# A hybrid two-layer model on eight cores: order of the feed-forward queues, ends of the attentions, place of the linear fold

## The chip, the cores and the metric

One Trainium2 chip; the program runs on all 8 cores. Each core has one sequence of the batch and, in the grouped linear stage, its own group of weights; the cores don't talk to each other. The time is device microseconds of the slowest core. On a core, TensorE, VectorE, ScalarE, GpSimd (POOL) and the DMA queue of SyncE (SP) each run their own list of instructions in order and meet at semaphores.

## The reference, cut to what matters

Each line adds a block of the layer-normed x (8 x 512 x 128, float32) to x:

```
x += patch_attn(norm(x))      # 16 heads of 8, softmax inside patches of 128
x += ffn(norm(x))             # product keys and an MLP
x += wide_attn(norm(x))       # 16 heads of 64, scores * 1/(64*64*16), 512 keys
x += ffn(norm(x))             # the same weights again
x += attn1(norm(x))           # 16 heads of 8, all 512 keys
x += ((norm(x) @ W1.T + b1) @ W2.T + b2)
x += attn2(norm(x))           # 16 heads of 8, all 512 keys
x += ((norm(x) @ W1.T + b1) @ W2.T + b2)   # the same weights again

ffn(h): q = h @ Wq; sim = q . keys (2 sides, 4 heads, 64 keys); top 8 of each side;
        top 8 of the 64 sums -> 8 experts of 512 for each head, softmax of their scores;
        sum over them of silu(h . down_embed[e]) * weight * up_embed[e]
        + silu(h @ Wg + bg) * (h @ Wu + bu) @ Wd + bd
```

## The kernel before, in words

A core holds its x as 4 tiles of 128 tokens by 128 features in SBUF. The eight blocks are eight stages, emitted by hand as one list for each engine: patch, ffn0, wide, ffn1, attn1, lin0, attn2, lin1. A stage begins when x is complete (x_ready). Each begins with the norm (class Norms): statistics on VectorE, the root of the variance on POOL (L784), xn on VectorE (L789), then transposes of xn on TensorE and a copy to SBUF. keep_clock_up (L752) multiplies the identity matrix by itself to fill TensorE; its output isn't used. PSUM has eight banks of 128 x 512 floats, and each stage gives them out by hand.

narrow_attention is patch (local: 8 steps of two heads) and attn1 and attn2 (16 steps of one head in 4 units of 128 queries). q and k are split into two float32r parts and spread by a matmul with a constant matrix (spread_group, L562) into rows of 32 for each head, four heads a group. For each step TensorE makes scores for the maxima (L613, L614), VectorE reduces them (L474, L478) and transposes the result (L485), and SP's queue writes it by four DMAs (L347) into a spare row of q, so that the second scores (L620, L621) come out with their maximum taken off; ScalarE makes exponentials of them (L419, L422). Maxima run LEAD = 3 steps ahead. The values of a finished group of heads are weighed on TensorE (L670, L673) in the steps of the next group, into one bank, which ScalarE copies out (outT, L434) before the next group can use it. The last steps have no maxima left beside them.

product_key_ffn keeps, for each tile, all 512 gate values of a head: exponentials of the sums of pairs (pair_scores L963) on ScalarE, and the mask of the best eight on VectorE (gates, L1068). turn_gates transposes them on TensorE by products with a diagonal matrix that also divides by the sum (L1163, and L1168 for the last chunk of columns); expert_products (L1083) multiplies with the hidden values, expert_output (L1180) goes through up_embed into the bank that already holds the MLP's part (L1174), and add_out (L1089) adds it to x. chunk_hidden (L1094) makes the MLP's hidden values. The tile's operations stand in a written order in each queue.

wide_attention splits the weights of q, k and v into two parts at its start: the first by ScalarE (L1549, L1554), the second by VectorE (L1618) and, for v, by POOL (L1503). Pairs of heads go through projections (L1686), maxima (L1699, L1583), exponent scores (L1723), exponentials, weighing (L1740) and sums.

linear_ffn has no activation between its two products, so the weights W2 W1 and the bias are folded into one matrix and one row (LinearWeights), by matmuls at the start of lin0, and used again in lin1.

## Time and profile before

| | |
|---|---|
| median of 3 runs | 465.85 us (464.24 to 481.1) |
| profiled execution | 465.01 us |
| its span, slowest core | 463.2 us (cores 459.6 to 463.2) |
| mean granted clock of a core | 0.888 to 0.904 |

Stages of the slowest core, from a table of windows (lengths, busy times in us, granted clock as a share of full speed):

| stage | from : to | TensorE | VectorE | ScalarE | POOL | clock |
|---|---|---|---|---|---|---|
| patch | 0 : 54 | 37.63 | 20.88 | 19.54 | 14.98 | 0.72 |
| ffn0 | 54 : 105 | 42.74 | 40.38 | 28.13 | 2.30 | 0.97 |
| wide | 105 : 246 | 132.63 | 85.22 | 53.42 | 61.22 | 0.95 |
| ffn1 | 246 : 296 | 42.88 | 40.18 | 25.97 | 2.28 | 0.93 |
| attn1 | 296 : 372 | 68.78 | 49.41 | 44.71 | 2.40 | 0.84 |
| lin0 | 372 : 379 | 4.28 | 3.75 | 1.47 | 2.29 | 1.00 |
| attn2 | 379 : 454 | 68.36 | 49.75 | 44.59 | 2.40 | 0.86 |
| lin1 | 454 : 463 | 4.21 | 2.65 | 0.60 | 2.28 | 0.77 |

A stage starts only when x is complete, so stages can be read one by one. A busy TensorE isn't one at its peak: a matmul that runs at half clock, or whose neighbour holds it up, counts as busy. Idle time of an engine is shown in brackets before the instruction that ended it, with the instruction that it waited for; that one is the last by the profile and not always the true one.

### The profile page before, as it was taken

To read this page: it belongs to the slowest core of one execution; us is meant where nothing else is said; L and a number is where in the kernel's file an instruction comes from. 1 tells how busy PE (TensorE), PEld (TensorE's weight loads), DVE (VectorE), ACT (ScalarE), POOL (GpSimd) and SP (SyncE) were. 2 spreads that over 40 slices of the span, in tenths; PEclk is the share of its full clock that TensorE was granted. 3 is DMA by queue.
4 is the path that set the end of the run, shared out by engine and by line. 5 is a ranking of instruction groups with operands and counts; after the bars stand their busy time and mean duration, and the time that the engine had idled before them with its cause. 6 is when DMAs were issued, how large, how long until landed. Compare 5 with 4: busy or idle time off the path is not lost.

```text
span 463.2 us, 6349 instructions; the slowest of 8 cores (459.6 to 463.2 us)
## 1 busy us (share of the span) xinstructions
PE 401.5 (87%) x2212; PEld 223.6 (48%) x2212; DVE 292.2 (63%) x680; ACT 218.4 (47%) x354; POOL 90.1 (19%) x94
## 2 busy tenths in 40 slices
PE   5776787987989999999998888999988979998894
PEld 2455443983444444445474388754323355442332
DVE  3541469785767676675205979568787255888623
ACT  2443356543264444432303566146677415667740
POOL 6600010002266445466201000010000021000001
PEclk8955899998899999999979979985699999569998
DMA  5500160000000000000003000000000000000000
GB/s 118 115 3 3 26 157 0 2 0 0 2 1 2 0 1 0 3 0 2 1 0 66 16 1 1 0 0 2 2 2 1 1 0 1 2 1 2 2 1 23
DMA packets 15392, 6.52 MB, mean 14 GB/s; under 512 B 10208, under 2 KB 14752, under 8 KB 15360
## 3 DMA queue, kind: packets, MB, share of 16 engines
q1 hardware_dynamic: 14688, 4.66, 4.6%
q0 software_dynamic: 672, 1.45, 1.7%
q8 instruction: 18, 0.29, 0.2%
q14 instruction: 14, 0.11, 0.1%
HBM read 5.71 MB, written 0.26 MB: 13 GB/s over the span
## 4 chain that ended last, share of the span: by engine, by line
PE 64%; DVE 21%; issue 6%; ACT 4%; POOL 2%; DMA 1%; SPq 0%; DVEq 0%; ACTq 0%; POOLq 0%
PE banks L614 9%; PE banks L673 7%; PE banks L1723 7%; PE banks L1740 5%; PE banks L1163 4%; PE banks L562 3%; PE banks L1174 3%; DVE attn_rowmax L478 3%; PE banks L621 2%; PE banks L1686 2%; DVE wide_rowmax L1583 2%; DVE ffn_pair L963 2%; DVE wide_rsum L1598 2%; DVE ffn_top L1043 2%; POOL norm_rstd L784 2%
## 5 line engine op out<-in xcount | busy, mean ns | idle before, releaser
L478 DVE TENSOR_REDUCE attn_rowmax<-banks 128x1 fp32r<-128x512 f32 x128 | 80.4, 675 | 17.3 <-PE banks L614 17.3
L422 ACT ACTIVATE attn_probs<-banks 128x1024 f32<-128x1024 f32 (+1 forms) x68 | 64.7, 975 | 28.5 <-PE banks L621 27.6
L614 PE MATMUL banks<-attn_k_rows,attn_q_rows 64*128 64x512 f32 x128 | 60.8, 572 | 6.4 <-DVE attn_rowmax L478 6.3
L784 POOL TENSOR_TENSOR norm_rstd<-norm_var_eps,power 128x4 f32<-128x4 f32 x8 | 9.1, 1141 | 292.0 <-DVE norm_var_eps L777 292.0
L621 PE MATMUL banks<-attn_q_rows,attn_k_rows 64*128 64x512 f32 x128 | 55.7, 535 | 0.5 <-DMA attn_q_rows<-attn_maxT 0.5
L1545 ACT ACTIVATE wide_probs<-banks 128x512 f32<-128x512 f32 x64 | 34.7, 595 | 42.9 <-PE banks L1723 42.9
L614 PEld LDWEIGHTS banks<-attn_k_rows,attn_q_rows 64*128 64x128 f32 x128 | 27.7, 235 | 48.1 <-DVE attn_rowmax L478 24.4
L1583 DVE TENSOR_REDUCE wide_rowmax<-banks 128x2 f32<-128x1024 f32 x32 | 38.8, 1211 | 15.1 <-PE banks L1699 14.7
L673 PE MATMUL banks<-attn_probs,spread_v_one 128*32 128x512 f32 x256 | 35.0, 631 | 3.0 <-ACT attn_outT L434 3.0
L1521 POOL TENSOR_TENSOR wide_part_sums<-wide_part_sums,wide_probs 128x512 f32<-128x512 f32 x28 | 35.3, 1280 | 9.6 <-ACT wide_probs L1545 9.6
L1740 PE MATMUL banks<-wide_probs,wide_v 128*64 128x512 f32 x128 | 34.8, 630 | 0.0
L621 PEld LDWEIGHTS banks<-attn_q_rows,attn_k_rows 64*128 64x128 f32 x128 | 26.3, 225 | 6.3 <-issue 3.7
L1518 POOL TENSOR_TENSOR wide_part_sums<-wide_probs 128x512 f32<-128x512 f32 x16 | 20.1, 1281 | 43.5 <-ACT wide_probs L1545 43.5
L1598 DVE RECIPROCAL wide_rsum<-banks 128x256 f32<-128x256 f32 x14 | 24.3, 1739 | 3.4 <-PE banks L1754 3.4
L1008 ACT ACTIVATE ffn_gate<-ffn_pair,ffn_neg_best 128x512 f32<-128x512 f32 x32 | 20.4, 708 | 7.8 <-PE banks L1168 7.8
L1163 PE MATMUL banks<-ffn_diag,ffn_gate 128*128 128x128 f32 x192 | 23.0, 277 | 0.0
L752 PE MATMUL banks<-ident 128*128 128x512 f32 x36 | 19.6, 657 | 3.4 <-POOL ident L1878 1.5
L1163 PEld LDWEIGHTS banks<-ffn_diag,ffn_gate 128*128 128x128 f32 x192 | 22.1, 192 | 0.2
L1068 DVE SCALAR_TENSOR_TENSOR ffn_gate<-ffn_pair,ffn_best,ffn_gate 128x512 f32<-128x512 f32 x32 | 21.9, 740 | 0.0
L963 DVE TENSOR_TENSOR ffn_pair<-ffn_sim 128x2048 f32<-128x2048 f32 x8 | 18.3, 2284 | 0.0
L1174 PE MATMUL banks<-ffn_w_wd,ffn_mlp_hidden 128*128 128x128 f32 x64 | 12.2, 380 | 5.8 <-DVE ffn_mlp_hidden L1094 5.8
L474 DVE TENSOR_REDUCE patch_rowmax<-banks 128x4 fp32r<-128x512 f32 x16 | 10.7, 672 | 10.1 <-PE banks L613 10.1
(256 smaller groups left out, 690.4 us busy)
## 6 DMA issues: line engine op xcount, KB each, us to landing
attn_q_rows<-attn_maxT SPq DMA_DIRECT2D x128, 0.5 KB
patch_q_rows<-patch_maxT SPq DMA_DIRECT2D x32, 1.0 KB
wide_w_q_whole<-in_L_attn_b_kernel_dram SPq DMA_DIRECT2D x1, 512.0 KB, 5.0
wide_w_k_whole<-in_L_attn_b_kernel_dram SPq DMA_DIRECT2D x1, 512.0 KB, 7.4
wide_w_v_whole<-in_L_attn_b_kernel_dram SPq DMA_DIRECT2D x1, 512.0 KB, 8.9
wide_w_wo<-in_L_attn_b_WO_dram SPq DMA_DIRECT2D x2, 256.0 KB, 6.3
lin_w_w<-in_L_ffn_W_dram SPq DMA_DIRECT2D x2, 256.0 KB, 3.8
x<-in_L_attn_a_x_dram SPq DMA_DIRECT2D x1, 256.0 KB, 3.3
```

The lines of the kernel that those rows point to most:

```text
L422: act.activation(probs[:, slot, SEQ * unit:SEQ * (unit + units)], bank, ACT.Exp, scale=D ** -0.5).then_inc(exp_done, units)
L478: dve.tensor_reduce(rowmax[:, step % 2, u:u + 1], bank, AX.X, ALU.max).then_inc(max_done, 1)
L614: return pe.matmul(bank, q[:, tile(unit)], k, start=True, stop=True)
L621: return pe.matmul(bank, k[:, tile(unit)], q, start=True, stop=True)
L673: last = pe.matmul(pv_banks[group][32 * j:32 * (j + 1), :], lhs, probs[:, slot, SEQ * kt:SEQ * (kt + 1)], start=(kt == 0), stop=(kt == TIL ...
L1163: pe.matmul(ps_gate[b][:, P * c:P * (c + 1)], gate[:, b, h, P * c:P * (c + 1)], diag[:, b, h, :], start=(h == 0 and c == 0), stop=False)
L1521: last = pool.tensor_tensor(part, part, p[:, kt, :], ALU.add)
L1545: act.activation(probs[:, pair % 2, h, kt, :], ps_exp[h], ACT.Exp, scale=SCALE).then_inc(exp_done, 1)
L1583: dve.tensor_reduce(rowmax[:, pair % 2, :, t], ps_max.rearrange("p (h k) -> p h k", h=2), AX.X, ALU.max).then_inc(max_done, 1)
L1598: dve.reciprocal(rsum[:, columns], ps_sums[:, columns]).then_inc(rsum_done, tiles.stop - tiles.start)
L1723: last = pe.matmul(ps_exp[h], left, right, start=(n == 0), stop=(n == 3))
L1740: last = pe.matmul(pv_bank(pair)[rows(h), :], v[:, kt, D * head:D * (head + 1)], probs[:, pair % 2, h, kt, :], start=(kt == 0), stop=(kt = ...
```

## The change

- **Narrow attention.** Step 0's first three score units (patch: the whole step) come before the spreads of group 1, and those of group 2 together after step 1. q of group 0 is spread into another bank, so that maxima don't wait for its second copy. ScalarE copies outT ahead of a step's exponentials. In the last three steps of attn1 and attn2 the weighing stands between the second and the third score unit.
- **Linear fold.** attn1 turns, folds and copies the linear weights and bias, in place of fillers; lin0 folds nothing. linear_ffn works in two halves with banks of their own, and writes the output in two DMAs.
- **Product keys.** On VectorE the last two MLP chunks come before the third tile's pair scores, the first expert product after the last tile's pair scores, the third expert product between the second and third head of the last gates; on TensorE expert output 2 comes before the last chunk of the last turn.
- **Wide weights.** ffn0 splits them: ScalarE all first parts, VectorE the second parts of q and k at the end. POOL's second part of v stands before three memsets.
- **Wide maxima.** For pair 0 the scores of odd tiles go to the banks of the exponent scores, so two pairs of banks take turns; q and k of pair 0 go to other banks, and TensorE's order follows.

```diff
@@ narrow_attention
+            if linear is not None:
+                linear.turn_on_scalar(act, ps_max[0])
...
+            if linear is not None:
+                linear.fold_on_scalar(act, ps_max[0])
             act.wait_ge(spread.minus_done, 1)
...
             for step in range(STEPS):
+                if out_group_at(step) is not None:
+                    act.wait_ge(pv_step, TILES * (out_group_at(step) + 1))
+                    act.activation(outT[:, out_group_at(step), :], ps_pv, ACT.Copy).then_inc(outT_done, 1)
                 for unit in range(0, UNITS, 2):
...
-                    if out_group_at(step) is not None and not unit:
...
+            if linear is not None:
+                linear.turn_on_tensor(pe, ps_max[0], ident)
+                pe.wait_ge(w_ready, 1)
+                linear.bias_on_tensor(pe, ps_max[2])
+            else:
+                keep_clock_up(pe, ps_max[0], ident, 2)
...
-            keep_clock_up(pe, ps_max[0], ident, 1)
+            if linear is not None:
+                linear.fold_on_tensor(pe, ps_max[0])
+            else:
+                keep_clock_up(pe, ps_max[0], ident, 1)
...
-            spread_group("k", 1)
-            spread_group("q", 1)
...
+                if step == 0 and linear is not None:
+                    pe.wait_ge(linear.fold_done, 2)
                 if step == 0:
                     pe.wait_ge(first_q_done, 1)
-                    pe.wait_ge(copy_done, copied("k", 0) if local else copied("q", 0))
+                    pe.wait_ge(copy_done, copied("k", 0))
...
-                    score_units(step, None, range(UNITS))
+                    score_units(step, None, range(3))
                 if step == 0:
-                    pe.wait_ge(b_done["q"], 1)
+                    spread_group("k", 1)
+                    spread_group("q", 1)
+                if not local:
+                    score_units(step, None, range(3, UNITS))
+                if step == 1:
                     spread_group("k", 2)
-                elif step == 1:
-                    pe.wait_ge(b_done["k"], 1)
+                    pe.wait_ge(copy_done, copied("q", 0) if not local else copied("k", 1))
+                    pe.wait_ge(first_q_done, 1)
                     spread_group("q", 2)
...
+                last_units = range(2, UNITS) if max_step is None and not local else range(0)
                 if local:
                     score_pairs(max_step, step)
                 else:
-                    score_units(max_step, step, range(UNITS))
+                    score_units(max_step, step, range(UNITS - len(last_units)))
                 if step >= PER_GROUP:
                     for kt in kts:
                         weigh_values(step // PER_GROUP - 1, kt)
+                score_units(None, step, last_units)
@@ product_key_ffn
             exponentials(2)
+            if wide is not None:
+                wide.first_parts(act, "qk")
             diagonals(2)
             exponentials(3)
             diagonals(3)
+            if wide is not None:
+                wide.first_parts(act, "v")
...
             top_pairs(2)
-            pair_scores(dve, 2)
             chunk_hidden(2)
             chunk_hidden(3)
+            pair_scores(dve, 2)
             gates(0)
             gates(1)
-            expert_products(0)
             top_pairs(3)
             pair_scores(dve, 3)
+            expert_products(0)
             expert_products(1)
             gates(2)
             add_out(0)
             add_out(1)
-            gates(3)
-            expert_products(2)
+            gates(3, expert_products)
+            if wide is not None:
+                wide.second_part(dve, "q")
             expert_products(3)
+            if wide is not None:
+                wide.second_part(dve, "k")
...
+                    if products is not None and h == 2:
+                        products(n - 1)
...
+                if output is not None:
+                    output(n - 1)
                 c = CH - 1
                 pe.wait_ge(gate_done, n + 1)
...
-            turn_gates(3)
-            expert_output(2)
+            turn_gates(3, expert_output)
@@ linear_ffn
-                sp.wait_ge(x_ready, TILES * (s.index + 1))
-                sp.dma_start(out_dram, x[:]).then_inc(stored, 16)
-                sp.wait_ge(stored, 16)
+                for half in range(2):
+                    tiles = slice(2 * half, 2 * (half + 1))
+                    sp.wait_ge(x_ready, TILES * s.index + 2 * (half + 1))
+                    sp.dma_start(out_dram[:, tiles, :], x[:, tiles, :]).then_inc(stored, 16)
+                sp.wait_ge(stored, 32)
@@ wide_attention
-        first_banks = {("q", 0): ps_exp[0], ("k", 0): ps_exp[1], ("q", 1): ps_proj["k"], ("k", 1): ps_pv}
+        first_banks = {("q", 0): ps_pv, ("k", 0): ps_sums, ("q", 1): ps_proj["k"], ("k", 1): ps_pv}
...
+        def max_pair(pair, t):
+            return t % 2 if pair == 0 else 0
...
-                elif t:
+                elif t and pair:
                     pe.wait_ge(max_done, TILES * pair + t)
+                elif t >= 2:
+                    pe.wait_ge(max_done, t - 1)
...
             scores_for_max(0, 0)
+            scores_for_max(0, 1)
             projection("q", 1)
-            scores_for_max(0, 1)
+            scores_for_max(0, 2)
+            pe.wait_ge(b_done["q"], 1)
             projection("k", 1)
-            scores_for_max(0, 2)
-            pe.wait_ge(w_a_done, 3)
+            scores_for_max(0, 3)
+            pe.wait_ge(weights.a_done, 3)
             values(0)
-            scores_for_max(0, 3)
             values(1)
```

## Rows read from the trace of the kernel before

**Rows 1.** Page, part 2: granted clock in 40 equal slices, tenths of full speed.

```profile
PEclk8955899998899999999979979985699999569998
```

**Rows 2.** Timeline of patch: start us, us, engine, line, operation, count, idle before and releaser.

```profile
17.80 1.29 DVE L474 TENSOR_REDUCE patch_rowmax<-banks 128x4 fp32r<-128x512 f32 x2 [1.88 <-PE banks L613]
...
25.46 0.20 DVE L485 STREAM_TRANSPOSE patch_maxT<-patch_rowmax 128x32 f32<-128x32 f32 x1
...
29.06 0.44 PE L613 MATMUL banks<-patch_k_rows,patch_q_rows 32*128 32x128 f32 x1 [1.14 <-ACT patch_q_rows L394]
...
36.25 0.20 DVE L485 STREAM_TRANSPOSE patch_maxT<-patch_rowmax 128x32 f32<-128x32 f32 x1
...
37.38 1.08 PE L670 MATMUL banks<-patch_probs,spread_v_one 128*32 128x128 f32 x16 [1.80 <-ACT patch_outT L434]
...
41.49 1.11 PE L620 MATMUL banks<-patch_q_rows,patch_k_rows 32*128 32x128 f32 x8
...
44.38 1.08 PE L670 MATMUL banks<-patch_probs,spread_v_one 128*32 128x128 f32 x16 [1.78 <-ACT patch_outT L434]
```

**Rows 3.** Timeline of the two product-key stages, TensorE and VectorE.

```profile
88.39 0.69 DVE L1083 TENSOR_TENSOR ffn_expert_hidden<-banks,ffn_expert_silu 128x512 f32<-128x512 f32 x1 [2.47 <-PE banks L1168]
...
93.61 0.68 DVE L1083 TENSOR_TENSOR ffn_expert_hidden<-banks,ffn_expert_silu 128x512 f32<-128x512 f32 x1
...
268.34 6.77 PE L1174 MATMUL banks<-ffn_w_wd,ffn_mlp_hidden 128*128 128x128 f32 x32 [2.90 <-DVE ffn_mlp_hidden L1094]
...
278.80 0.69 DVE L1083 TENSOR_TENSOR ffn_expert_hidden<-banks,ffn_expert_silu 128x512 f32<-128x512 f32 x1 [3.77 <-PE banks L1168]
...
293.18 2.16 PE L1180 MATMUL banks<-ffn_w_up,ffn_expert_hidden 128*128 128x128 f32 x16
```

**Rows 4.** Root on POOL: its timeline row in wide, all eight by line; wide maxima, timeline.

```profile
106.59 1.97 POOL L784 TENSOR_TENSOR norm_rstd<-norm_var_eps,power 128x4 f32<-128x4 f32 x1 [46.37 <-DVE norm_var_eps L777]
...
L784 POOL TENSOR_TENSOR norm_rstd<-norm_var_eps,power x8: 1017/1024/1966, 5.6 to 454.9; 128x4 f32<-128x4 f32 x8
...
119.66 1.23 DVE L1583 TENSOR_REDUCE wide_rowmax<-banks 128x2 f32<-128x1024 f32 x1 [0.97 <-PE banks L1699]
...
121.60 1.23 DVE L1583 TENSOR_REDUCE wide_rowmax<-banks 128x2 f32<-128x1024 f32 x1 [0.71 <-PE banks L1699]
```

**Rows 5.** Timeline of attn1: q's rows, maxima, a weighing, the last scores.

```profile
304.16 0.75 DVE L466 TENSOR_SCALAR attn_q_rows<-banks,spread_mask 128x512 fp32r<-128x512 f32 x1 [0.85 <-PE banks L562]
...
306.86 1.29 DVE L478 TENSOR_REDUCE attn_rowmax<-banks 128x1 fp32r<-128x512 f32 x2 [1.95 <-PE banks L614]
...
344.49 0.69 DVE L478 TENSOR_REDUCE attn_rowmax<-banks 128x1 fp32r<-128x512 f32 x1 [0.93 <-PE banks L614]
...
347.26 0.69 DVE L478 TENSOR_REDUCE attn_rowmax<-banks 128x1 fp32r<-128x512 f32 x1 [0.20 <-PE banks L614]
...
354.71 1.06 PE L673 MATMUL banks<-attn_probs,spread_v_one 128*32 128x512 f32 x8 [0.65 <-ACT attn_outT L434]
...
360.54 1.42 PE L621 MATMUL banks<-attn_q_rows,attn_k_rows 64*128 64x512 f32 x4
```

**Rows 6.** Timeline of attn1, TensorE: the same weighing at half and at full clock.

```profile
329.91 1.93 PE L673 MATMUL banks<-attn_probs,spread_v_one 128*32 128x512 f32 x8
...
345.67 1.06 PE L673 MATMUL banks<-attn_probs,spread_v_one 128*32 128x512 f32 x8
```

**Rows 7.** Timeline of lin0 and lin1, POOL and VectorE; the output's DMA (KB, us to landing).

```profile
376.11 1.26 POOL L1301 TENSOR_TENSOR x<-x,lin_w_folded_bias 128x512 f32<-128x512 f32 x1 [1.68 <-DVE lin_w_folded_bias L1262]
...
377.94 0.75 DVE L1321 TENSOR_TENSOR x<-x,banks 128x256 f32<-128x256 f32 x2 [1.98 <-PE banks L1342]
...
457.14 1.26 POOL L1301 TENSOR_TENSOR x<-x,lin_w_folded_bias 128x512 f32<-128x512 f32 x1 [1.23 <-DVE lin_xn L789]
...
459.68 0.75 DVE L1321 TENSOR_TENSOR x<-x,banks 128x256 f32<-128x256 f32 x2 [2.62 <-PE banks L1342]
...
out_dram<-x SPq DMA_DIRECT2D x1, 256.0 KB, 2.3
```

More of the change, by code:

```diff
@@ L216, in scalar_part, with narrow_attention @@
                                    ACT.Copy).then_inc(self.matrix_done, 1)
-def narrow_attention(program, stage, weights, spread, local, start=None, prefetch=None):
+def narrow_attention(program, stage, weights, spread, local, start=None, prefetch=None, linear=None):
     D, MAX_ROW, v_one = Spread.D, Spread.MAX_ROW, spread.v_one
@@ L1305, in _ @@
         def _(act):
-            if fold:
-                weights.scalar_part(act, fold_banks)
-            act.wait_ge(xnT_full, 1)
-            act.activation(xnT[:], ps_xnT, ACT.Copy).then_inc(xnT_done, 1)
+            for half in range(2):
+                act.wait_ge(xnT_full, half + 1)
+                act.activation(xnT[:, half], ps_xnT[half][:, 0:2 * P], ACT.Copy).then_inc(xnT_done, 1)
         @s.vector
@@ L1553, in _ @@
             first_part("k", 0)
-            act.activation(parts["v"][:, 0], weights.whole["v"][:], ACT.Copy).then_inc(w_a_done, 1)
             first_part("q", 1)
@@ L1614, in _ @@
             norms.vector_part(dve)
-            for n in range(2):
-                dve.wait_ge(w_a_done, n + 1)
-                first, second = (parts["qk"[n]][:, j] for j in range(2))
-                dve.tensor_tensor(second, weights.whole["qk"[n]][:], first.bitcast(F32), ALU.subtract)\
-                    .then_inc(w_b_done, 1)
-                if n == 0:
-                    norms.apply(dve, xn, xn_done)
+            norms.apply(dve, xn, xn_done)
             dve.wait_ge(xa_done, 1)
@@ L1944, in build @@
         product_key_ffn(program, "ffn1", ffn_weights, load_later=load_last)
-        narrow_attention(program, "attn1", attn1_weights, spread, False)
-        linear_ffn(program, "lin0", linear_weights, fold=True)
+        narrow_attention(program, "attn1", attn1_weights, spread, False, linear=linear_weights)
+        linear_ffn(program, "lin0", linear_weights)
         narrow_attention(program, "attn2", attn2_weights, spread, False)
```

128 lines of the change are left out of this document (66 added, 62 removed).

## The prediction

> **What bounds the kernel now.** I read the page first: a span of 463.2 us, eight stages one after the other, and a strip of the granted clock that stands at half speed in long stretches (5 is 1.2 GHz, 9 and above nearly 2.4) [rows 1]. TensorE is at the end of most waits, but its busy share says little, since a matmul that is slowed by the clock counts as busy too. So I cut the span into its stages and read each stage's timeline for the places where an engine with work left stands idle, and asked what ended the wait. Five kinds of wait come out, and the change touches each of them.
>
> In the local attention (patch) the weighing of values of steps 4 and 6 waits 1.80 and 1.78 us for ScalarE's copy of an earlier group's result [rows 2], because that copy stands behind the step's exponential. In both product-key stages VectorE, which has work left, waits for turned gates, 2.47 and 3.77 us [rows 3]. In the wide attention the first pair's maxima come with holes of 0.97 and 0.71 us [rows 4], since one pair of banks is filled and read in turn. In the plain attentions the first maximum comes 2 us after the first rows of q are there, and at steps 8 and 12 a copy is waited for [rows 5]. In the linear stages the final addition waits for one product over all four tiles [rows 7].
>
> **The change part by part.** All sums are made against the profiled execution, 465.01 us (its span of 463.2 and 1.8 around it); the median of the three runs is 465.85.
>
> *Patch.* Step 0's scores go ahead of the spreads of k and q for group 1. First maxima then start about 0.8 earlier than 17.80: the four spread matmuls were between. Everything behind is paced by the maxima's trip through a DMA: the transposed maxima of step 2 are there at 25.66 and the step's scores start at 29.06, 3.4 us later [rows 2] (the row names a copy by ScalarE that was done by then; I take it to be the DMA); so 0.75 is carried on. Then the copy goes ahead of the exponential. At step 4 weighing would start when that step's scores end, 1.8 us sooner; step 6's scores (41.49) then come up against their own maxima, transposed at 36.45 and usable 3.4 later, at 39.85, so 1.6 of it is kept; at step 6 the next 1.78 is gained whole. Sum: 0.75 + 1.6 + 1.75 = 4.1. The bounds are 2.5, if the DMA queue (four issues a step) is late, and 5, if the clock comes back sooner.
>
> *Product-key stages.* Two MLP chunks move ahead of the third tile's pair scores, so the hidden products are ready 2 us sooner, and TensorE, which waited 2.90 for them [rows 3], starts them sooner. VectorE pays about 0.3, as the last chunk isn't out of TensorE when it asks. The first expert product moves behind the last tile's top pairs and pair scores, the work that in the old order stood between the first product (88.39, 0.69 long) and the second (93.61) [rows 3]: 4.5 us of own work take the place of the wait. The turned gates, 2 us sooner too, are there by then even if a part of TensorE's turn runs at half clock. VectorE gains 2.47 - 0.3 = 2.2 and 3.77 - 0.3 = 3.5.
>
> The end gets worse. Product 2 is put between heads 1 and 2 of the last gates: VectorE issues it 0.6 us in front of two masks that TensorE waits for. And output 2 is put ahead of the last chunk of the turn: it is half of the sixteen matmuls of 2.16 us [rows 3]. Before, it ran beside product 3 and cost nothing; now it stands on the path with 0.9. The tail is 1.5 longer. In ffn0 the two second parts of the wide weights come into this tail as well: the one for q lies under output 2 and the last chunk, the one for k under output 3, and I charge 0.1. Net: ffn0 -0.6, ffn1 -2.0. The bounds of each tail's cost are 0 and 2.5.
>
> *Wide.* VectorE's split of q no longer runs beside POOL's root, which took 1.97 us here, against a median of 1.02 over the eight stages [rows 4]; xn waits for it, so I take 0.95. ScalarE's three first parts go into ffn0, where it waits for VectorE anyway. For pair 0 the maxima use two pairs of banks in turn; VectorE's holes of 0.97 and 0.71 vanish, but TensorE must still do two value products, wait for a copy and fill before it turns the maxima, so I count 1.3 of 1.68 (bounds 0 and 1.7). Two waits are new to TensorE's queue there: projection k of pair 1 waits for q's second part, values 0 for k's; both end before the scores ahead of them do. The value weights' second part on POOL comes before three memsets, whose first reader is a DMA more than 10 us later: nothing. Sum: -2.25.
>
> *Plain attentions.* Scores of step 0 now need q of kind 0 and k alone. The first maxima can start when q_rows are written (304.91) and the value products are through, about 305.75 against 306.86 [rows 5]: 1.1 sooner. In attn1 the linear fold replaces filler matmuls; its bias product stands in front of the transposes of xn for about 0.25, and its fold replaces a filler of the same length. Step 0's scores, and all of TensorE's queue behind them, now wait for the folded weights too; these are two small copies that need only the fold, and come before ScalarE's copy of k's rows. Groups 2 of k and q, now spread together after step 1, take what they took apart. So -0.85 in attn1, -1.1 in attn2. At step 8 VectorE's hole of 0.93 goes to the 0.20 of other steps, and at step 12 the 0.65 of TensorE goes [rows 5]. The copy's wait now stands ahead of the step's exponentials on ScalarE, but they wait for the same weighing, and for scores that come later: none is late. That is 0.7 + 0.65 in each stage. In the last three steps the weighing is put between scores 1 and 2, which now have something to cover their wait for banks; the last quartet took 1.42 [rows 5]; of this I take 0.4 in each stage (bounds -0.5 and +1). Sum: attn1 -2.6, attn2 -2.85.
>
> *Linear stages.* POOL adds the bias as soon as xn is there: 1.23 us after its root in lin1, 1.68 in lin0 [rows 7], so 0.45 sooner in lin0. The first half's product comes out before that addition is done, so it becomes the bound: lin0 376.11 - 0.45 + 1.26 = 376.92 against 377.94, lin1 457.14 + 1.26 = 458.40 against 459.68. With a semaphore's 0.1 that is -0.9 and -1.2. The output goes out in two DMAs, the last 0.75 after the first addition begins, as before, with 128 KB where 256 KB took 2.3 [rows 7]; I count no gain from the smaller one.
>
> Sum: 4.1 + 0.6 + 2.25 + 2.0 + 2.6 + 0.9 + 2.85 + 1.2 = 16.5, so 465.0 - 16.5 = **448.5 us**.
>
> **The rivals.** *The maxima's DMAs are late instead.* They take 3.4 us from transpose to scores [rows 2]. If that is the true pace of all three attentions, patch keeps 2.5 of 4.1, and the starts of attn1 and attn2 (0.85 and 1.1) are given back: 3.5 less, 452. For it: step 2's row shows that the scores begin just then. Against it: at steps 8 and 12 it is the copy that ends the wait, not a DMA.
>
> *The two output DMAs run one after the other.* One of 256 KB took 2.3 us [rows 7]. If most of that is a cost of each DMA, and the second waits for it, the end comes up to 2.3 later: 450.8. Against it: the maxima's transfers, four a step, are issued closer together than the 3.4 us that they take [rows 2].
>
> By the Trainium skill, "DMA: Bandwidth & Descriptors", section "Anatomy of one DMA", each DMA has a fixed cost of about 2.0 us, which speaks against cutting one in two. The output's row agrees in size; by an estimate from that page alone, paid in turn, the time would be 450.5, and paid side by side it would be the forecast.
>
> *The product-key tails eat their gain.* If product 2 must wait for its turned gates inside the last gates, masks and TensorE wait for each other, and the tail is 3 longer rather than 1.5; with a further 1 for second parts that show: 4 less, 452.5. For it: the end of this stage is a relay of two engines. Against it: the turn of tile 2 ends 0.5 before VectorE asks, by my sum.
>
> *A stretch at half clock disappears.* Work stands closer now. Where the clock is half, eight weighing matmuls take 1.93, at full clock 1.06 [rows 6]. If one attention keeps the full clock, its two spreads in the loop, its first weighing and its start give about 4: 444.5. For it: attn1's clock fell behind a sparse stretch. Against it: VectorE still sets the pace there, and leaves TensorE sparse.
>
> *Slower: the clock stays at half through the weighing.* It returned in both plain attentions only after the first weighings. The price: a weighing is 0.87 longer at half clock [rows 6], and a step, by estimate, 1.1 with its scores. With 8 more steps in each of the two stages that is 17.6 us, over the gain of 16.5: 466.1. It is slower than before from the point at which 15 such steps run at half clock. Against it: the density of these steps doesn't change.
>
> *The change doesn't do what it says* can hardly be: it is order in queues written out by hand.
>
> **How the numbers follow.** My forecast has 0.57 (own range 445 to 452), the late maxima 0.15, the output DMAs 0.05, the tails 0.10, the clock gained 0.10, the clock lost 0.03. The range has to leave out no more than 0.2: from 444 to 456, where the upper end adds the late maxima and the tails to the forecast (3.5 and 4). A change of 2% (about 9.3 us) is what a measurement of this kernel can tell from none; the border is 456.5. Faster by more needs over half of the sum, and comes in all cases but the last unless losing rivals meet with the low ends of the unknowns: 0.87. Within: 0.10. Slower: 0.03.
>
> **What would show it.** The weighing of steps 4 and 6 of patch starts without a wait for L434's copy; exponentials of that stage's step 6 follow their DMA. VectorE has no wait ahead of the expert products, but one inside the last gates, and the last chunk of the turn has output 2 ahead of it. The root in wide takes 1.0. The first plain maximum comes about 10 us after the stage begins rather than 11, steps 8 and 12 look like others, and the linear additions start behind POOL's. The prediction is wrong if patch gains under 2 or if a product-key stage gets longer, and wrong in sign if the strip of the clock stays low beyond the first weighings.

## The result, and the profile after

The changed kernel takes 451.58 us (median of ten runs, 451.28 to 475.99) and its profiled execution 452.58 us, with a span of 450.7 us on core 0 (cores 445.8 to 450.7). Runs in which the cores of one die were held to a lower clock, six of the ten of the kernel before among them, are left out of every comparison, and so are two cores held like that in t2_tensor. The ratio of the rest is **0.971, 95% interval 0.9695 to 0.9728**, which is 13.4 us off the 465.0 of the kernel before. I had forecast 16.5 less and 448.5 us, with 444 to 456 as the range.

The root on POOL begins every stage, so the distances between its eight starts are the stages' lengths. Medians over the eight cores of one execution, us:

| | patch | ffn0 | wide | ffn1 | attn1 | lin0 | attn2 | lin1 |
|---|---|---|---|---|---|---|---|---|
| before | 51.80 | 49.30 | 140.44 | 49.55 | 76.42 | 6.64 | 74.87 | 8.21 |
| after | 48.29 | 50.07 | 137.30 | 47.45 | 73.93 | 5.75 | 72.86 | 6.88 |
| difference | -3.5 | +0.8 | -3.1 | -2.1 | -2.5 | -0.9 | -2.0 | -1.3 |
| forecast | -4.1 | -0.6 | -2.25 | -2.0 | -2.6 | -0.9 | -2.85 | -1.2 |

ffn0 has the wrong sign, and the two plain attentions fall short. Each row below answers to the group of before that is named. The strip of the granted clock [rows 1], from the page of the changed kernel:

```profile
PEclk8855899999999999999978999985599999559999
```

The 8 in the 11th slice (the start of wide) and the 7 in the 24th (ffn1) of before are both 9 here; the 7 in the 21st, at the end of wide, stays. Timeline of patch [rows 2] in the changed kernel:

```profile
18.38 1.29 DVE L480 TENSOR_REDUCE patch_rowmax<-banks 128x4 fp32r<-128x512 f32 x2 [1.05 <-PE banks L626]
...
37.14 0.20 DVE L491 STREAM_TRANSPOSE patch_maxT<-patch_rowmax 128x32 f32<-128x32 f32 x1
...
36.40 1.08 PE L683 MATMUL banks<-patch_probs,spread_v_one 128*32 128x128 f32 x16
...
40.52 1.11 PE L633 MATMUL banks<-patch_q_rows,patch_k_rows 32*128 32x128 f32 x8
41.56 1.08 PE L683 MATMUL banks<-patch_probs,spread_v_one 128*32 128x128 f32 x16
```

Neither weighing (36.40, 41.56) has a wait in front any more. The first maximum at 18.38 isn't sooner than the 17.80 of before, as the core shown here had 6.8 us of half clock at its start and the one of before 3.4; on the cores with 3.4 us it comes 11.4 to 11.6 after the stage's root, against 12.2 to 12.6 before. Timeline of ffn0 (first three rows) and ffn1 [rows 3]:

```profile
81.30 2.92 PE L1191 MATMUL banks<-ffn_diag,ffn_gate 128*128 128x128 f32 x24 [2.03 <-ACT ffn_diag L1033]
...
89.14 1.28 DVE L1108 TENSOR_TENSOR ffn_expert_hidden<-banks,ffn_expert_silu 128x512 f32<-128x512 f32 x2
...
97.14 1.61 PE L1191 MATMUL banks<-ffn_diag,ffn_gate 128*128 128x128 f32 x12 [0.30 <-DVE ffn_gate L1093]
...
262.02 3.84 PE L1204 MATMUL banks<-ffn_w_wd,ffn_mlp_hidden 128*128 128x128 f32 x32 [0.91 <-DVE ffn_mlp_hidden L1119]
267.89 2.92 PE L1191 MATMUL banks<-ffn_diag,ffn_gate 128*128 128x128 f32 x24 [2.03 <-ACT ffn_diag L1033]
...
284.89 1.06 PE L1210 MATMUL banks<-ffn_w_up,ffn_expert_hidden 128*128 128x128 f32 x8
285.78 1.06 PE L1198 MATMUL banks<-ffn_diag,ffn_gate 128*128 128x128 f32 x8
...
286.93 0.69 DVE L1108 TENSOR_TENSOR ffn_expert_hidden<-banks,ffn_expert_silu 128x512 f32<-128x512 f32 x1 [2.47 <-PE banks L1198]
```

VectorE's wait ahead of the expert products is gone, as forecast; but TensorE's 2.90 for hidden products became 0.91, and a wait of 2.03 for ScalarE's diagonals took the rest. At the end output 2 stands ahead of the last chunk, and VectorE waits 2.47 for that chunk; inside the last gates, where I had expected its wait, it has none. The product-key stage that gets longer, ffn0, is one of the signs that I had named for being wrong. Root by line, and wide's first maxima by timeline [rows 4]:

```profile
L803 POOL TENSOR_TENSOR norm_rstd<-norm_var_eps,power x8: 1017/1020/1036, 5.6 to 443.8; 128x4 f32<-128x4 f32 x8
...
111.14 1.23 DVE L1622 TENSOR_REDUCE wide_rowmax<-banks 128x2 f32<-128x1024 f32 x1 [0.65 <-PE banks L1737]
...
112.88 3.48 DVE L1622 TENSOR_REDUCE wide_rowmax<-banks 128x2 f32<-128x1024 f32 x3
```

No root takes over 1.04, and the maxima have no holes. attn1, VectorE and TensorE [rows 5, 6]; this stage's root starts at 290.51:

```profile
299.37 3.24 DVE L484 TENSOR_REDUCE attn_rowmax<-banks 128x1 fp32r<-128x512 f32 x5 [0.83 <-PE banks L627]
...
306.28 0.69 DVE L484 TENSOR_REDUCE attn_rowmax<-banks 128x1 fp32r<-128x512 f32 x1 [1.79 <-PE banks L627]
...
337.72 0.49 PE L627 MATMUL banks<-attn_k_rows,attn_q_rows 64*128 64x512 f32 x1 [0.38 <-DVE attn_rowmax L484]
```

The first maximum comes 8.86 after the root, against 9.85 before. Then there is a hole of 1.79 where before had 0.93. The linear stages and the output [rows 7]:

```profile
367.38 1.27 POOL L1337 TENSOR_TENSOR x<-x,lin_w_folded_bias 128x512 f32<-128x512 f32 x1 [1.23 <-DVE lin_xn L808]
...
368.79 0.75 DVE L1354 TENSOR_TENSOR x<-x,banks 128x256 f32<-128x256 f32 x2 [1.48 <-POOL x L1337]
...
out_dram<-x SPq DMA_DIRECT2D x2, 128.0 KB, 1.9
```

**Same work, two clocks.** A stage's length differs from core to core, and the granted clock shows why. Two windows of before, over the MLP's output products just ahead of the first turns of ffn0, cores 0 and 7 (columns: length, busy time of the five engines with counts, clock, DMA):

```profile
79.00:84.00 5.00, 3.41 (x30) 3.41 (x31) 4.89 (x16) 5.00 (x11) 0.00 (x0) 1.00 0.00 0
...
79.00:84.00 5.00, 4.76 (x28) 4.76 (x29) 4.86 (x18) 5.00 (x12) 0.00 (x0) 0.66 0.00 0
```

Core 7, on which my sum was made, had a stretch at half clock there, and its products took 5.47 us, where core 0's took 3.84. On core 0, at full clock, the wait that I had read as 2.47 [rows 3] is 1.10:

```profile
88.38 0.69 DVE L1083 TENSOR_TENSOR ffn_expert_hidden<-banks,ffn_expert_silu 128x512 f32<-128x512 f32 x1 [1.10 <-PE banks L1168]
```

So I compare cores with the same pattern of half clock:

| stage, its half clock | before | after |
|---|---|---|
| ffn0, none | 48.61 to 48.63 (4 cores) | 49.38 to 49.41 (3) |
| ffn0, 3.4 us | 49.96 to 49.97 (4) | 50.07 to 50.08 (4) |
| wide, 10.2 us at its end alone | 140.79 to 140.90 (3) | 138.85 to 138.92 (2) |
| ffn1, 6.8 / 3.4 / none | 49.6 (5) / 48.2 to 48.3 (3) / - | - / - / 47.45 (8) |
| attn1, 20.5 us | 75.40 to 75.53 (3) | 73.04 to 73.61 (4) |
| attn1, 23.9 us | 76.39 to 76.57 (5) | 74.24 to 74.61 (4) |
| attn2, 20.5 us | 74.76 to 75.30 (6) | 72.50 to 72.94 (7) |

### The profile page after: what moved, and what is told of

Read it like the earlier page. It is cut to its first block, busy times and chain, and to the rows that moved or that the text cites. A ratio compares the mean times of both kernels' runs of the same rounds, so it can differ in the third digit from the quotient of the medians.

```text
span 450.7 us, 6357 instructions; the slowest of 8 cores (445.8 to 450.7 us)
## 1 busy us (share of the span) xinstructions
PE 396.5 (88%) x2210; PEld 219.6 (49%) x2210; DVE 292.0 (65%) x680; ACT 219.8 (49%) x356; POOL 89.2 (20%) x94
## 4 chain that ended last, share of the span: by engine, by line
PE 64%; DVE 21%; issue 7%; ACT 4%; POOL 2%; DMA 1%; POOLq 1%; SPq 0%; DVEq 0%; ACTq 0%
PE banks L627 9%; PE banks L686 7%; PE banks L1761 7%; PE banks L1778 5%; PE banks L576 4%; PE banks L1191 3%; DVE attn_rowmax L484 3%; DVE wide_rowmax L1622 2%; DVE ffn_pair L982 2%; PE banks L634 2%; PE banks L1833 2%; DVE wide_rsum L1637 2%; PE banks L705 2%; DVE ffn_gate L1093 2%; PE banks L1721 2%
## 5 line engine op out<-in xcount | busy, mean ns | idle before, releaser
L627 PE MATMUL banks<-attn_k_rows,attn_q_rows 64*128 64x512 f32 x128 | 59.6, 565 | 6.7 <-DVE attn_rowmax L484 6.6
L1622 DVE TENSOR_REDUCE wide_rowmax<-banks 128x2 f32<-128x1024 f32 x32 | 38.6, 1211 | 13.0 <-PE banks L1737 12.6
L1761 PE MATMUL banks<-wide_q_a,wide_k_a 64*128 64x512 f32 x64 | 16.0, 495 | 0.2
```

What stands on the lines that cost most here:

```text
L627: return pe.matmul(bank, q[:, tile(unit)], k, start=True, stop=True)
L1622: dve.tensor_reduce(rowmax[:, pair % 2, :, t], ps_max_pairs[max_pair(pair, t)].rearrange("p (h k) -> p h k", h=2), AX.X, ALU.max).then_inc ...
L1761: last = pe.matmul(ps_exp[h], left, right, start=(n == 0), stop=(n == 3))
```

## The experiments

All edits but one are made to the changed kernel; stage lengths are medians over the cores, or those of cores with the same half clock where that is said.

**1. The ends of the product-key stages.** t1_tail puts both back:

```diff
-            gates(3, expert_products)
+            gates(3)
+            expert_products(2)
...
-            turn_gates(3, expert_output)
+            turn_gates(3)
+            expert_output(2)
             expert_output(3)
```

> The changed kernel with the ends of both product-key stages as before (third expert product after the last gates, expert output 2 after the whole last turn); the rest of the change stays. Theory A, the new end costs what my sum charged, 1.5 us in each stage: from the first mask of the third tile's gates to the next root ffn1 goes from 13.56 back to 12.08 us and the stage from 47.45 to 46.0; ffn0 gets 1.2 to 1.5 shorter (the two second parts of the wide weights stay in its end); the whole 2.7 to 3 us under the changed kernel, a ratio to the kernel before of about 0.965. Rival B, the end is longer only because of the second parts: ffn1 stays at 47.45, ffn0 too, ratio 0.971. Rival C, the old end brings back a wait that lets the granted clock fall in ffn1: over 47.45.

ffn1 45.98 on all cores, ffn0 48.0 at full clock: 1.47 and 1.4 shorter. A holds for both stages. For the whole I had expected a ratio of about 0.965; it is 0.9693 (0.9643 to 0.9743): the median core gains 2.0 us on the changed kernel (445.4 against 447.4), the slowest only 0.5. The slowest core of the profiled execution (449.2) had 33.8 us of half clock at the end of patch, where the changed kernel's slowest had 27.3, and it ran on into ffn0: patch took 0.9 more, and ffn0, with two stretches, 1.4 more than at full clock. Both had the 10.2 us at the end of wide. TensorE's end of ffn1 in that run:

```profile
281.68 2.84 PE L1192 MATMUL banks<-ffn_diag,ffn_gate 128*128 128x128 f32 x24
284.36 1.06 PE L1199 MATMUL banks<-ffn_diag,ffn_gate 128*128 128x128 f32 x8
285.25 2.16 PE L1211 MATMUL banks<-ffn_w_up,ffn_expert_hidden 128*128 128x128 f32 x16
```

It is busy without a gap; every instruction put in front of the last chunk is on the path. t2_tensor takes only TensorE's lines of that diff, t3_vector only VectorE's:

> The changed kernel with TensorE's end as before (expert output 2 after the last chunk of the last turn), but VectorE's third expert product still between the second and third head of the last gates. If output 2 ahead of the last chunk is what costs (0.9 of the 1.5 us in my sum), ffn1 is 46.5; if it is the two masks that TensorE gets 0.6 us later, ffn1 is 46.9 or more.

> The counterpart: VectorE's end as before (third expert product after the last gates), TensorE's expert output 2 still ahead of the last chunk of the turn, so that the chunk waits for a product that comes after the gates. If the masks were what cost, ffn1 is 46.9; if output 2 is on the path, it is no shorter than 47.45, since the output now also starts later.

t2_tensor's ffn1 is 46.56 on six cores, 0.90 less, just what I had charged output 2; t3_vector's is 47.20, 0.25 less, where I expected 46.9 or nothing. The other 0.3 comes only with both.

**2. The order ahead of the third gates.** t4_head undoes it alone, d2_pk undoes it with the ends:

```diff
             top_pairs(2)
+            pair_scores(dve, 2)
             chunk_hidden(2)
             chunk_hidden(3)
-            pair_scores(dve, 2)
             gates(0)
             gates(1)
+            expert_products(0)
             top_pairs(3)
             pair_scores(dve, 3)
-            expert_products(0)
```

> The changed kernel with VectorE's order before the third tile's gates as in the kernel before (last two MLP chunks behind the third tile's pair scores, first expert product ahead of the last top pairs); the new end stays. Theory A, most of ffn1's gain is the granted clock: TensorE's wait for hidden products of 2.9 us comes back, with it a stretch at half clock at the first turns, and ffn1 gets 2.2 to 3.6 us longer (49.7 to 51), ffn0 0.7 to 1.4 longer. Rival B, it is the order alone, as my sum had it: VectorE waits again, 3.5 us in ffn1 and 2.2 in ffn0, at whatever clock. Rival C, the clock stays full in both stages without the change: then ffn1 is only about 0.8 longer, which is what the kernel before shows from core to core when its 1.4 us for each such stretch is taken off.

> The changed kernel with the whole product-key order of before on VectorE and TensorE; the split of the wide weights stays in ffn0. Theory A, at the same clock the new order of these stages costs: ffn0 48.6 to 48.8 at full clock against 49.39, ffn1 46.9 to 47.0 at full clock against 47.45; the whole median of cores 1 to 1.5 shorter. Rival B, the new order is what keeps ffn1 at full clock: then stretches at half clock return in ffn1 on most cores, and it is 48.2 to 49.6 as in the kernel before.

t4_head: ffn1 48.43 to 48.46 on six cores at full clock, 1.0 longer, and 49.5 and 49.8 on two with a stretch at half clock; ffn0 50.09 at full clock, 0.7 longer. C is nearest on six cores (1.0 where it had 0.8); A's stretch came back on two. The ratio is 0.9802 (0.9726 to 0.9878), which leaves open whether the change is worth 2% without this part. d2_pk: ffn0 48.71 to 48.78 and ffn1 46.97 at full clock, 0.7 and 0.5 *shorter* than in the changed kernel; but six of eight cores have a half-clock stretch in ffn1 and 48.3. Its ratio, 0.9712 (0.9677 to 0.9748), is that of the changed kernel. So at the same clock the new order of these stages loses: 0.7 and 1.0 gained ahead, 1.4 and 1.5 lost at the end. In these executions the clock gave that back: with the old order ahead 8, 2 and 6 of 8 cores had a stretch in ffn1 (before, t4_head, d2_pk), in the changed kernel none. That the new order prevents the stretch isn't shown, as experiment 5 has stretches with it.

d3_best keeps the old ends and goes for the wait of 2.03:

```diff
             exponentials(0)
-            exponentials(1)
             diagonals(0)
+            exponentials(1)
             diagonals(1)
...
             top_pairs(3)
-            pair_scores(dve, 3)
             expert_products(0)
+            pair_scores(dve, 3)
             expert_products(1)
```

> The changed kernel with the old ends of the product-key stages and two edits that the runs point to: ScalarE makes the diagonal of tile 0 ahead of the exponentials of tile 1, since the first turn waits 2.0 us for it, and the first expert product goes ahead of the last pair scores again but behind the last top pairs. Theory A, the first turn is the bound of the product-key head where the clock is half: ffn0 loses the second product's wait (1.27) on cores with that stretch, and 0.4 elsewhere, as output 0 leaves TensorE free sooner; ffn1 45.6, ffn0 47.6; the whole 448 to 450. Rival B, VectorE sets the pace up to the third tile's gates: both stages as with the old ends alone, 48.0 (48.7 with the stretch) and 46.0.

TensorE in ffn0 of this run, core 0:

```profile
75.81 1.84 PE L1205 MATMUL banks<-ffn_w_wd,ffn_mlp_hidden 128*128 128x128 f32 x15
77.48 2.84 PE L1192 MATMUL banks<-ffn_diag,ffn_gate 128*128 128x128 f32 x24
...
88.85 2.08 PE L1211 MATMUL banks<-ffn_w_up,ffn_expert_hidden 128*128 128x128 f32 x8 [1.64 <-DVE ffn_expert_hidden L1108]
90.72 4.81 PE L1192 MATMUL banks<-ffn_diag,ffn_gate 128*128 128x128 f32 x24
```

The wait for diagonals is gone, which shows that they held the first turn. It only moved: 1.64 appears ahead of output 1, and the clock falls there on five cores (a turn of 2.84 takes 4.81). ffn0 is 49.1 to 50.6 on these and 48.65 to 48.68 on the other three, 0.6 longer than with the old ends alone (48.0); ffn1 is 45.97 to 45.99 on six cores, as with the old ends alone, and 47.15 and 48.67 on two with a stretch at half clock. In ffn1 B holds; in ffn0, where B had 48.0, neither theory does. The whole is 449.94 us, **0.9667 (0.9644 to 0.9691)**, the best ratio measured and below that of the changed kernel; but its own two edits lost in ffn0. What it has over the changed kernel are the old ends; against t1_tail, most of its cores met the shorter stretch at the end of wide (137.3 where five of t1_tail's had 138.9); that this makes the difference between the two isn't shown.

**3. The plain attentions.** x1_best (old ends too) spreads group 2's q one step later, s3_last undoes the last steps' order, d1_order the order around step 0:

```diff
x1_best
-                    pe.wait_ge(copy_done, copied("q", 0) if not local else copied("k", 1))
...
+                if step == (1 if local else 2):
+                    pe.wait_ge(copy_done, copied("q", 0) if not local else copied("k", 1))
...
s3_last
-                last_units = range(2, UNITS) if max_step is None and not local else range(0)
+                last_units = range(0)
d1_order
+            spread_group("k", 1)
+            spread_group("q", 1)
             def operands(step, unit):
...
-                    score_units(step, None, range(3))
+                    score_units(step, None, range(UNITS))
                 if step == 0:
-                    spread_group("k", 1)
-                    spread_group("q", 1)
-                if not local:
-                    score_units(step, None, range(3, UNITS))
-                if step == 1:
                     spread_group("k", 2)
```

> The changed kernel with three edits: both ends of the product-key stages as before; in ffn1 the first two additions to x put behind the third expert product, in the hole ahead of the fourth; in attn1 and attn2 q of group 2 spread after step 2's score units instead of in one block with k after step 1. Theory A, in the plain attentions the 1.0 to 1.1 us won at the start are given back because four spreads in one block keep TensorE from step 2's scores while VectorE waits (1.2 to 1.8 us at about 15 us into the stage): then that wait shrinks to half and attn1 (73.93 in the changed kernel) and attn2 (72.86) are 0.6 to 0.9 shorter. Rival B, the pace is set by the maxima's way through the DMA queue: the wait only moves behind step 2 and both stages keep their length. Rival C, TensorE has as much work as time there: same length too, but with no idle time of TensorE before step 3. For the product-key stages I expect ffn0 48.7 (median; 48.0 at full clock) and ffn1 45.6; the whole 446 to 448 by A, 448 to 449.5 by B or C.

VectorE's maxima in attn2 of x1_best (its root starts at 367.71):

```profile
382.23 1.84 DVE L484 TENSOR_REDUCE attn_rowmax<-banks 128x1 fp32r<-128x512 f32 x3
385.00 0.69 DVE L484 TENSOR_REDUCE attn_rowmax<-banks 128x1 fp32r<-128x512 f32 x1 [0.94 <-PE banks L627]
...
388.72 0.69 DVE L484 TENSOR_REDUCE attn_rowmax<-banks 128x1 fp32r<-128x512 f32 x1 [1.14 <-PE banks L627]
```

Step 2's maxima come at once; the wait stands one step later. attn1 is 74.6 to 74.7 (23.9 us of half clock) and attn2 73.0 (20.5): no gain. TensorE has no gap over 0.1 but one of 0.27 between 7 and 22 us after the root, so C holds at the clock that it had. From 14.2 us after the root that clock is half on this core. In the changed kernel's attn1 (core 0) the four spreads after the fall take 2.06 us, against 1.2 for the four before it; what full clock would leave of the wait isn't shown. The additions that this kernel also moved in ffn1 gave nothing (45.98 as in t1_tail), for TensorE sets the end there too. The whole: 449.06 and 452.14.

> The changed kernel without the reordering of the last three steps of attn1 and attn2 (weighing again behind all four score units). Theory A, worth the 0.4 us per stage of my sum: both stages 0.4 longer, seen between the last maximum and the output projection (14.9 us in the changed kernel, 16.0 in the one before). Rival B: that whole 1.06 us is the copy's earlier place; then nothing changes here. Rival C: the reordering costs, and both stages get shorter.

> The changed kernel with step 0's place in the narrow attentions as before: group 1's k and q spread ahead of step 0's scores, group 2's k after step 0 and q after step 1; banks, copies and the rest stay new. Theory A (what the moved spread showed): in attn1 and attn2 TensorE is busy without a gap until step 3, so the order is worth nothing there: first maximum 1.0 later, both stages within 0.3 of the changed kernel at the same stretch of half clock (attn1 73.1 to 73.6 with 20.5 us, 74.2 to 74.6 with 23.9; attn2 72.5 to 72.9 with 20.5). Rival B (my sum): 0.85 and 1.1 longer. In patch both expect what the first row of exponentials showed, 0.6 to 0.8 longer between the first spread and the next root.

s3_last: attn1 73.01 to 73.61, attn2 72.48 to 72.91 at 20.5 us of half clock: no change, B. d1_order: attn1 73.82 to 73.91 and attn2 73.08 to 73.45 at the same 20.5 us, 0.5 longer each, between A and B; five cores of attn2 had more half clock and 74.1 to 75.3. patch's median is 0.55 longer, with half-clock patterns that aren't alike (0.1 to 0.6 on cores that are).

**4. The copy of outT.** s2_copy puts it behind the step's first exponentials again; c1_copy makes this one move alone in the kernel before:

```diff
             for step in range(STEPS):
+                if out_group_at(step) is not None:
+                    act.wait_ge(pv_step, TILES * (out_group_at(step) + 1))
+                    act.activation(outT[:, out_group_at(step), :], ps_pv, ACT.Copy).then_inc(outT_done, 1)
                 for unit in range(0, UNITS, 2):
...
-                    if out_group_at(step) is not None and not unit:
...
```

> The changed kernel with ScalarE's copy of outT behind the step's first exponentials again, in all three narrow attentions. Theory A (my sum): the waits of steps 4 and 6 of patch come back, 1.8 us each, and the stage gets 3.3 to 3.7 longer (48.3 to about 51.8); in attn1 and attn2 one wait of 0.65 of TensorE and one hole of 0.9 of VectorE come back, 1.0 to 1.4 each. Rival B: patch's gain came from the earlier start and the clock, and the copy's place matters less than 1 us, because the exponential that it was behind is waited for anyway.

> The kernel before with one edit alone: ScalarE's copy of outT ahead of the step's exponentials in the three narrow attentions. Theory A, this edit stands by itself: patch 3.4 shorter (median 51.8 to 48.4), attn1 1.25 (76.4 to 75.2) and attn2 1.6 (74.9 to 73.3) shorter, the other stages as before but for the clock, together 6 us, nearly half of what the whole change gives. Rival B, it needs the earlier start of the maxima to be worth that: patch gains 2.5 or less, since step 6's scores then wait for their own maxima.

s2_copy: patch 51.69, +3.4; attn1 +1.3 and attn2 +1.6 at 20.5 us of half clock. Both waits of [rows 2] are back:

```profile
37.01 1.08 PE L683 MATMUL banks<-patch_probs,spread_v_one 128*32 128x128 f32 x16 [1.80 <-ACT patch_outT L438]
...
44.01 1.08 PE L683 MATMUL banks<-patch_probs,spread_v_one 128*32 128x128 f32 x16 [1.78 <-ACT patch_outT L438]
```

c1_copy: patch -3.2, attn1 -1.5, attn2 -0.7 (all its cores had 23.9 us of half clock in attn2, where the kernel before had 20.5 or less); its one execution took 458.74 us, 6.3 below the kernel before. A holds in s2_copy, and in c1_copy for patch and attn1; attn2's 1.6 can't be read there. By the medians 5.4 of the 6.3 are in the three attentions. So three lines moved are, in one execution, nearly half of the whole change.

**5. Wide, the fillers and the output.** w1_bank lets pair 0's maxima use one pair of banks (and TensorE's order follows), w2_split splits the weights in wide again, o1_out writes the output in one DMA, x2_fill and x3_fill add fillers to t1_tail:

```diff
w1_bank
-            return t % 2 if pair == 0 else 0
+            return 0
w2_split
             norms.vector_part(dve)
+            weights.second_part(dve, "q")
             norms.apply(dve, xn, xn_done)
+            weights.second_part(dve, "k")
...
x2_fill (x3_fill: 2 for 1)
+            pe.wait_ge(normed_done, TILES * LAST)
+            keep_clock_up(pe, ps_pv, ident, 1)
             add_last_sums(2)
+            keep_clock_up(pe, ps_pv, ident, 1)
```

> The changed kernel with the first pair's maxima in wide on one pair of banks again and TensorE's order as before; weights still split in ffn0. Theory A (my sum): VectorE's holes of 0.97 and 0.71 come back and the first exponentials, 16.51 us after the root in the changed kernel against 20.10 before, come 1.3 later. Rival B: the holes come back but the stage keeps its length but for 0.3, since the turn of the maxima waits for two value products and a copy anyway, and nearly all that wide gained is the split (0.95) and the start at full clock (projections 0.85 to 0.96 long instead of 1.39 to 1.65).

> The changed kernel with the wide weights split in wide again, by all three engines as in the kernel before; the maxima stay on two pairs of banks and the product-key order stays new. Theory A (my sum): POOL's root takes 1.97 us again and xn waits for it, wide 0.95 to 1.2 longer at the same pattern of the clock; ffn0 0.1 shorter at most. Rival B: VectorE's second part for k between xn and the second part of xn's transpose costs too, and projections run at half clock again at the start, together 2 or more. Rival C: the split's real price was in ffn0: its end gets 0.5 or more shorter without the two second parts, so moving it was no gain.

w1_bank: wide 0.95 to 1.05 longer at every pattern of half clock, with holes of 0.59 and 0.59 ahead of the third and fourth maximum; nearer A. w2_split: wide 138.2 against 137.14 to 137.37 with 6.8 us of half clock at the end, +0.9; ffn0 at the same clock as in the changed kernel (49.38, 50.07). A; the second parts cost ffn0 nothing.

> The changed kernel with both ends of the product-key stages as before, and two filler products of the identity matrix in wide's last step, one ahead of and one behind the last sums. With the old ends alone wide's end had 10.2 us at half clock on five of eight cores and the slowest core gained only 0.5 of 2.9. Theory A: the clock falls there because the sums are products with one column, and the fillers shorten or remove that stretch: wide 135.5 to 137.3 on all cores, cost of the fillers 0.5 each, the whole 447 to 449. Rival B: the clock falls all the same and wide is 1 us longer: 451 to 452.

> As the run before, with two filler products at each of the two places. Theory A: if one filler isn't enough, two keep the clock; wide pays 2 us for them and gains up to 4.8 on a core that had the long stretch. Rival B: wide is 2 us longer than without fillers.

The clock falls all the same, as B had it, but at a higher price than its 1 and 2 us. x2_fill 0.9763 (0.9731 to 0.9796); wide 140.75, 1.9 longer than t1_tail's cores with the same stretch; x3_fill 142.56, 3.7 longer. In x2_fill the clock was down by the first filler (TensorE, core 0):

```profile
225.29 2.46 PE L1809 MATMUL banks<-wide_ones,wide_probs 128*128 128x1 f32 x16
227.61 2.06 PE L771 MATMUL banks<-ident 128*128 128x512 f32 x2
```

The same two products take 1.02 at full clock. And a stretch came back in ffn1 on six and eight cores, so that stage's clock isn't tied to its order alone: here the new order ahead was in place.

> The changed kernel with the output written by one DMA of 256 KB after the last addition instead of two of 128 KB. Theory A, the two run side by side and the smaller last one lands no sooner: lin1's length from its root to the end stays within 0.15 of 6.88. Rival B, the two go one after the other: one DMA is then 0.5 to 2 us faster. Rival C, the second is faster because it is half as large: one DMA is 0.2 to 0.8 slower.

lin1 7.15 to 7.57, median 7.17, 0.28 longer: C.

## Why the prediction was right or wrong

*Product-key stages: the step that failed.* I wrote that TensorE "starts them sooner" and that the turned gates would come 2 us sooner too. The hidden products did come 2 us sooner. The turn didn't: at full clock it starts 26.5 us after ffn0's root in both kernels. It multiplies by ScalarE's diagonals, which my sum put at nothing. Core 0 in before (three rows) and in the changed kernel:

```profile
80.59 3.84 PE L1174 MATMUL banks<-ffn_w_wd,ffn_mlp_hidden 128*128 128x128 f32 x32 [2.90 <-DVE ffn_mlp_hidden L1094]
84.46 2.92 PE L1163 MATMUL banks<-ffn_diag,ffn_gate 128*128 128x128 f32 x24
83.93 2.43 ACT L1014 ACTIVATE ffn_diag<-ident,ffn_zinv 128x128 f32<-128x128 f32 x8
...
80.76 2.44 ACT L1033 ACTIVATE ffn_diag<-ident,ffn_zinv 128x128 f32<-128x128 f32 x8
```

The turns (84.46, and 81.30 after) start 0.53 and 0.54 after the diagonals begin. In before the MLP's output products end at the same moment within 0.1 us, and I had looked only at that chain, which the profile named; on core 7, at half clock, these products were the later ones. d3_best, which makes the first diagonals sooner, removes the wait of 2.03. So the head gave 0.7 and 1.0 instead of 2.2 and 3.5; besides, 2.47 and 3.77 were waits of a core at half clock (1.10 on others in ffn0). The end cost 1.4 and 1.5, as charged (0.9 for output 2 confirmed by itself). At one clock that is +0.8 and +0.5. ffn1's -2.1 looks like my -2.0 and is another thing: at full clock the order loses 0.5, and half-clock stretches of 1.3 to 2.6 us in price are absent: that part of the total came right by luck. ffn0 on the slowest cores (49.96 to 49.39) looks like my -0.6 too, and compares a core with a stretch to one without.

*Plain attentions: the start was mis-sized.* The first maxima came 1.0 and 1.1 sooner, as said; of this 0.5 is kept, not 0.85 and 1.1. My rival had the give-back at the right place but for the wrong reason: not the DMAs are late, TensorE's queue is full at the clock that it had (x1_best). The last three steps' 0.4 measured 0. The copy, 0.7 + 0.65 in my sum, measured 1.3 and 1.6.

*Patch: right in mechanism.* The copy gave 3.4 of 3.35, the start 0.55 of 0.75. The limit that I set for step 6's scores is there, but cost nothing that can be seen. In the changed kernel the loading of their weights waits for the maxima's DMA, as it does not in before or in s2_copy:

```profile
40.52 0.92 PEld L633 LDWEIGHTS banks<-patch_q_rows,patch_k_rows 32*128 32x128 f32 x8 [0.34 <-DMA patch_q_rows<-patch_maxT]
```

TensorE's products fill the time until then, within 0.1 us, and the scores start 3.4 after their transpose begins.

*Wide: 1.9 at one clock where I had 2.25* (split 0.9 of 0.95, banks 1.0 of 1.3); the rest of -3.1 is less half clock. *Linear stages: near in size.* lin0 is as forecast; in lin1 0.3 of the 1.3 is the smaller last DMA, for which I had counted nothing, so the rest is 1.0 of 1.2.

The terms at one clock sum to some 10.5: 3.5 + 2 + 2 + 2.1 + 0.9 + 1.3 less 1.3 in the product-key stages. The other 3 us to 13.4 are, by difference, the clock; the medians show fewer stretches worth some 2.6 in ffn1 and 1.2 in wide, of which the slowest core need not have met all. That is my rival of a stretch that disappears, to which I gave 0.10, in ffn1 and wide rather than in an attention. The time lies in my range, then, partly by a term that was not in the sum. The output DMAs don't run in turn: two of 128 KB end 0.28 sooner than one of 256 KB (o1_out), so the rival that had them one after the other is out. The Trainium skill, "DMA: Bandwidth & Descriptors", section "Anatomy of one DMA", states for GpSimd's path a fixed cost of about 2.0 us for each DMA beside a part that grows with its bytes. On SP's queue here 1.9 us for 128 KB and 2.3 for 256 KB agree with it within half a us, and o1_out shows that two of them overlap.

*Open:* why some cores get the stretch in ffn1 or the longer one at the end of wide and others not. It varied with edits elsewhere and between cores of one run; what decides it wasn't settled.

## What to carry to other kernels

When a wait is taken away, look for the second chain that ends at the same place: here hidden products and diagonals arrived together, and moving one did not move the turn. Read a wait on several cores before pricing it, because a stretch at half clock doubled its size on one core and not on the next. The cheapest edit was the best: a copy that frees a bank, put ahead of exponentials that wait anyway, gave 6.3 of 13.4 us in one execution.

## What the runs showed of the hardware

The granted clock fell while TensorE counted as busy throughout: in x2_fill (core 0) sums with one output column ran without a break from 223.48 on, and the clock was at half speed, 1.2 GHz, from 226.5 to 236.7; the fillers at 227.61 and 232.73 didn't raise it. That the single column is the cause wasn't tested. A saving of 2.0 us on the median core (t1_tail) moved the slowest core by 0.5, since there the slowest core was one that met the longest stretches at half clock.
